# Moving weight loads of an attention to ScalarE's DMA queue, with the other queue's program unrolled

## The diff under test

The loads of groups 2 and 3 and the first three feed-forward pieces are issued by ACT, behind the same bodies as before, and no longer by SP. On SP the loops of both attentions become Python loops, so that counts are constants, and the `settle` calls between two waits (an increment of a semaphore) go. The load of group 1, the later feed-forward pieces and, in the second attention, all loads stay on SP.

```diff
         def sp_k(sp, a, tt):
             sp.wait_ge(s_k_lo, 2 * a + tt + 1)
-            settle(sp, s_passed_sp)
             sp.wait_ge(s_score, 4 * a)
-            settle(sp, s_passed_sp)
             sp.dma_start_transpose(kT[:, tt, :, :, :].rearrange("p a h k -> p (a h) k"),
...
         def sp_flip(sp, i, h):
             sp.wait_ge(s_pt_lo, 4 * i + h + 1)
-            settle(sp, s_passed_sp)
             sp.wait_ge(s_att, 2 * i - 1 + h // 2)
-            settle(sp, s_passed_sp)
             sp.dma_start_transpose(probsT[:, h, :, :, :, :].rearrange("p a t k q -> p (a t k) q"),
...
                     body(hg * B + b + 1, b, hg % 2, b + 1, hg % 2, extra, None,
                          hg + 1 if prepares and b == LOOK else None)
+                    if extra_load and b > SPLIT:
+                        extra_load(hg + 2, b - SPLIT - 1)
                 body(hg * B + B, B - 1, hg % 2, 0, (hg + 1) % 2, None, hg)
+                if extra_load:
+                    extra_load(hg + 2, 2)
...
                 def load_behind(i, group, which):
                     flips(i)
-                    sp.wait_ge(s_wlo, NP * (group - 1) + starts[which[-1] + 1])
-                    settle(sp, s_passed_sp)
-                    load(sp, group, which)
...
-                with sp.Fori(0, NG - 2) as hg:
-                    with sp.Fori(0, LOOK) as b:
+                for hg in range(0, NG - 2):
+                    for b in range(0, LOOK):
                         flips(hg * B + b + 1)
...
-                for n, last in enumerate((0, 2, 3)):
+                for n in range(3):
                     flips((NG - 2) * B + SPLIT + 2 + n)
-                    sp.wait_ge(s_wlo, NP * (NG - 1) + starts[last + 1])
-                    ternary.load(sp, n)
...
+            def extra_load(group, n):
+                last = (0, 2, 3)[n]
+                act.wait_ge(s_wlo, NP * (group - 1) + starts[last + 1])
+                if group < NG:
+                    load(act, group, ((0,), (1, 2), (3,))[n])
+                else:
+                    ternary.load(act, n)
...
-            groups(act, body, extra_split=extra_split, extra_last=extra_last if rms else None)
+            groups(act, body, extra_split=extra_split, extra_last=extra_last if rms else None,
+                   extra_load=extra_load if rms else None)
```

More of the change, by code:

```diff
@@ L389, in attention @@
         s_now = s.sem("now")
-        s_passed_sp = s.sem("passed_sp")
         s_mat, s_row, s_tops, s_prep, s_whi, s_wlo = (s.sem(n) for n in ("mat", "row", "tops", "prep", "whi", "wlo"))
@@ L1192, in prime, with groups @@
                 eng.sem_inc(sem, count)
-        def groups(eng, body, prepares=False, extra_look=None, extra_split=None, extra_last=None):
+        def groups(eng, body, prepares=False, extra_look=None, extra_split=None, extra_last=None, extra_load=None):
             for hg in range(NG - 1):
@@ L1294, in group_of @@
                 sp_tops(sp, hg + 1)
-                with sp.Fori(LOOK, SPLIT_END) as b:
+                for b in range(LOOK, SPLIT_END):
                     flips(hg * B + b + 2)
@@ L1299, in group_of @@
                     load(sp, hg + 2)
-                with sp.Fori(SPLIT_END, B) as b:
+                for b in range(SPLIT_END, B):
                     flips(hg * B + b + 2)
@@ L1311, in _ @@
             tail.sync(sp)
-            with sp.Fori(0, B - 1) as b:
+            for b in range(0, B - 1):
                 flips((NG - 1) * B + b + 2)
```

## What the kernel has to compute

```python
q = (hidden_states @ Wq).reshape(B, Sq, H, D)
k = (encoder_hidden_states @ Wk).reshape(B, Skv, H, D)
v = (encoder_hidden_states @ Wv).reshape(B, Skv, H, D)
q = rmsnorm(q, gq)
k = rmsnorm(k, gk)
scores = jnp.einsum('bqhd,bkhd->bhqk', q, k) * scale
attn = jax.nn.softmax(scores, axis=-1)
out = jnp.einsum('bhqk,bkhd->bqhd', attn, v)
return out.reshape(B, Sq, H * D) @ Wo
```

## The kernel as it stood

| | before |
|---|---|
| time, median of 3 runs | 2181.46 us (2181.14 to 2182.73) |
| profiled execution, its own time | 2180.06 us |
| its span | 2178.8 us |
| PE busy | 1995.8 us (92%) |
| DVE busy | 1528.7 us (70%) |
| ScalarE (ACT) busy | 1134.4 us (52%) |
| POOL busy | 757.2 us (35%) |
| DMA queue of SP (q1), share of 16 engines | 30.3% |
| mean granted TensorE clock | 0.971 |

### One profiled run, no edit

One profiled execution on the slowest core, in us unless ns is written; L12 is line 12 of the kernel. 1 busy time (PEld: TensorE's weight loads), 2 busy tenths in 40 slices (PEclk: granted clock), 3 DMA queues, 4 the chain that ended last, 5 costly groups with the idle time before them and its releaser, 6 DMA issues. The chain is left out here.

```text
span 2178.8 us, 37490 instructions
## 1 busy us (share of the span) xinstructions
PE 1995.8 (92%) x11876; PEld 1163.1 (53%) x11876; DVE 1528.7 (70%) x3525; ACT 1134.4 (52%) x2340; POOL 757.2 (35%) x1396
## 2 busy tenths in 40 slices
PE   2899999999999946999689999999998998999999
PEld 1455555555555522444466676667765554444444
DVE  7688788888877867999878687687667896221221
ACT  4566656656666766777635445444443686111211
POOL 1465555656555514565133333333333000000000
PEclk9899999999999977999799999999999999999999
DMA  4333443545443362000043434333433640000000
GB/s 178 97 83 88 113 73 73 117 87 83 101 114 73 74 188 92 0 0 0 16 102 59 103 63 105 55 61 59 85 59 59 150 110 27 11 10 20 3 16 19
DMA packets 368323, 153.97 MB, mean 71 GB/s; under 512 B 341986, under 2 KB 344034, under 8 KB 366626
## 3 DMA queue, kind: packets, MB, share of 16 engines
q1 hardware_dynamic: 368016, 151.99, 30.3%
q10 hardware_dynamic: 144, 0.00, 0.0%
HBM read 63.84 MB, written 4.21 MB: 31 GB/s over the span
## 5 line engine op out<-in xcount | busy, mean ns | idle before, releaser
L765 ACT ACTIVATE l0x_probs<-l0x_score,l0x_bias,l0x_gain_q 128x256 f32<-128x256 f32 x256 | 142.0, 564 | 163.3 <-DVE l0x_bias L900 162.8
L765 ACT ACTIVATE l1x_probs<-l1x_masked,l1x_bias 128x256 f32<-128x256 f32 x256 | 127.7, 500 | 149.5 <-DVE l1x_halves L934 89.0
L75 PE MATMUL l1x_proj<-l_xT,l1x_W 128*128 128x256 f16 x1536 | 180.5, 275 | 2.8 <-DVEq L1192 2.8
L75 PE MATMUL l0x_proj<-l_w,all_cT 128*128 128x512 f16 x768 | 179.3, 384 | 2.8 <-DVEq L1192 2.8
L1099 POOL TENSOR_SCALAR l1x_recip_up<-l1x_recip,l1x_mask_now 128x2 f32<-128x2 f32 x128 | 45.8, 358 | 383.3 <-DVE l1x_recip L915 274.2
L75 PE MATMUL l0x_out<-l_w,l0x_oT 128*128 128x512 f16 x768 | 177.3, 381 | 0.0
L75 PE MATMUL l1x_out<-l1x_W,l1x_oT 128*128 128x512 f16 x768 | 171.3, 380 | 0.0
L75 PE MATMUL l0x_proj<-l_w,l_xT 128*128 128x512 f16 x768 | 171.0, 379 | 0.0
L75 PEld LDWEIGHTS l1x_proj<-l_xT,l1x_W 128*128 128x128 f16 x1536 | 151.5, 99 | 34.9 <-issue 3.7
L934 DVE SCALAR_TENSOR_TENSOR l0x_halves<-l0x_probs,l0x_recip_up,l0x_halves 128x256 f16<-128x256 f32 x256 | 112.5, 481 | 49.1 <-POOL l0x_halves L1103 48.2
L1123 POOL TENSOR_TENSOR l0x_root<-l0x_variance,all_minus_half 128x4 f32<-128x4 f32 x128 | 137.1, 1071 | 10.7
(11 more groups left out here) (263 smaller groups left out, 4420.0 us busy)
## 6 DMA issues: line engine op xcount, KB each, us to landing
mid_stage<-in_gu_idxT SPq DMA_DIRECT2D x32, 344.0 KB, 4.9
mid_stage<-in_wq SPq DMA_DIRECT2D x8, 1024.0 KB, 5.3
mid_stage<-in_wo SPq DMA_DIRECT2D x8, 1024.0 KB, 9.2
mid_stage<-in_down_idxT SPq DMA_DIRECT2D x34, 128.0 KB, 2.6
all_x<-in_x SPq DMA_DIRECT2D x4, 1024.0 KB, 15.0
l_xT<-in_out_wT SPq DMA_DIRECT2D x4, 1024.0 KB, 13.8
out_x<-all_x SPq DMA_DIRECT2D x16, 256.0 KB, 2.0
mid_stage<-in_gate_wT SPq DMA_DIRECT2D x3, 1024.0 KB, 5.3
```

Of the source, the lines that this page charges most:

```text
L75: mm = pe.matmul(out, lhs(a, k), rhs(b, k), start=first and n == 0, stop=last and n == len(passes) - 1)
L765: ins = nc.scalar.activation(probs[:, h % 2, qt, :], src, ACT.Exp, bias=bias[:, h, qt:qt + 1], scale=gain_q[:, qt, h:h + 1] if rms else -1 ...
```

## A guess before measuring

The prediction took PE to bound both attentions, with its waits for turned halves within the change's reach. It summed 2181.5 - 7 + 2 = 2176.5 us, range 2167 to 2190 us.

## Timing with the edit

About level: a run takes 0.34% less time than it did.

The changed kernel takes 2174.53 us (median of 9 runs, 2171.61 to 2177.94) against 2181.46 us (9 runs, 2179.86 to 2185.0): a ratio of 0.9966, 95% interval 0.9956 to 0.9976, so about 6.9 us less. The profiled execution after took 2171.61 us, the fastest of the nine and 2.9 us under their median; that of before took 2180.06 us, 1.4 us under its own. So the pair of profiles shows some 1.5 us more gain than the medians.

A forecast was written before the change was run, and what follows sets the result against it.

The forecast's parts named there:

- 7 us gained: Both attentions, SP ahead of turns: two steps of 0.12 us, so 0.24 us in each of some 30 PE waits.
- 2 us lost: First attention: 1 MB loads in flight beside the next block's first turns, 0.25 us on each of nine.
- PE's waits for turned halves: Both attentions: what the change can reach, 15.8 us for k in the first, 21.7 us for probabilities in the second.
- Half of the 0.24 us ahead of a turn goes: SP, from the end of k's low half to its turn's issue: removing register arithmetic and settles saves 0.12 us.
- waits that were counted as lying inside the second attention: PE's waits for probabilities without the longest, which belongs to the stage's start: 15.9 us in 15 waits.
- The queue was not blocked by the loads before: SP's queue before: load out at 210.44 us, next turn at 218.24, with nothing in flight by then.
- A separate queue shares engines rather than waiting its turn: Loads on ACT's queue beside turns: reason given, with part of the delay meeting slack, for 0.25 us on each of nine.
- GpSimd's wait of 5.07 us at 88 us: POOL's wait behind the first full load, taken to show what a turn beside weights can cost.
- The load goes out behind the last exponential: ACT: load issued after the exponential ending at 216.16 us, so 1 MB is in flight beside the next block's first turns.

## Looking back

### Why the prediction came out right, and where its terms were off

The forecast was 2176.5 us, made of 7 us gained and 2 us lost; 2174.53 us was measured, 6.9 us less than the 2181.46 us before. **The main cause is the time from the end of VectorE's low half to the issue of the turn on SP, which fell from 163 to 28 ns in the median because two semaphore increments ahead of every turn went.** With SP's program written out and the increments gone, and every load left on SP's queue, the kernel took 2168.72 us against 2181.24 us, 12.5 us less. With the increments put back into that same program it took 2179.92 us against 2180.46 us. Of this gain the moved loads gave back about half: with everything changed, the kernel is 5.8 us slower than with every load left on SP's queue.

- *What bounds the stages: PE's waits for turned halves.* Right. They fell by 9.4 us in the two attentions in the profiled execution, whose span fell by 8.5 us. Eight increments put ahead of every turn of the changed kernel lengthened the reaction by 489 ns, and nothing else was changed; that cost 53.9 us.
- *Half of the 0.24 us ahead of a turn goes, 0.12 us, of register arithmetic and settles together.* The half was wrong: nearly all of it went. Over the 64 turns of k, from one of which the 0.24 us was read, the median fell from 236 to 28 ns; over the turns of probabilities it fell from 163 to 28 ns, and that this is close to 0.12 us is luck. The runs put the gain on the settles: 61 to 65 ns each (eight of them ahead of a turn made 517 ns of 28, two made 157), though the record of one is 17 ns. Writing the loops out gained nothing measurable by itself. The Trainium skill (Perfetto Trace Analysis, Per-engine timelines) says of an instruction that the sequencer handles alone that the profile reports only its execution; the wait ahead of it and the push of its semaphore update behind it are left out. The trace agrees: 17 ns shown, 61 ns paid.
- *7 us gained, two reactions in each of some 30 waits.* The mechanism was right and the size too small: 12.5 us. With SP's program alone changed, PE's waits for k in the first attention fell from 15.8 to 11.0 us and those for probabilities in the second from 21.7 to 16.5 us, 10.0 us together, where the profiled executions differ by 10.2 us. (Two of the waits that were counted as lying inside the second attention, 6.4 us of its 15.9, stand at its end.) With the reactions as measured, two of 0.135 us in each of 15 waits for probabilities and 0.135 and 0.21 us in each of 15 for k, the same count gives about 9 us, not far from the 10.2 us of the profiled executions; where the rest of the 12.5 us between the medians lies no trace shows.
- *The queue was not blocked by the loads before.* Right: with the program alone changed and the loads in the same queue as the turns, the first attention was at its shortest, 713.2 us.
- *2 us lost by loads in flight beside turns, 0.25 us on each of nine.* The size was too small: the change took 2174.53 us and the same program without moved loads 2168.72 us, 5.8 us. That the place of the loads in time is the cause is shown: held on ScalarE's queue until both turns of k had landed, they cost nothing measurable (2169.27 us). How a load delays the turn behind it is shown only in part. In the trace after, GpSimd went on 2.89 to 5.56 us after the issue of the first turn behind each of the nine loads, 3.1 us more in all than with the loads on SP's queue, where the first attention is 3.4 us shorter. But four turns of the nine, with the load alone beside them, landed in 2.74 to 3.20 us, where an undisturbed one takes 2.73; the three latest, 3.94 to 5.41 us, had a packet of a queue that the profile marks as instruction in flight too. With the loads on SP's queue, and landed by then, three of these nine turns had such an instruction packet beside them and landed in 3.56, 4.27 and 4.40 us. So how much of the 5.8 us is load and how much instruction packet stays open. With the loads moved but the settles kept the loss was 2.0 us with an interval of about 2 us either way; there too GpSimd was 4.1 us late in all and the first attention 4.0 us longer, so in the profiled executions a slower SP hid none of it, and why the medians differ stays open.
- *A separate queue shares engines rather than waiting its turn.* Borne out by moving the loads in time on ScalarE's queue. With a load sent out behind a turn of k that was still in flight, that turn landed in 6.1 us where an undisturbed one took 2.7, with no instruction packet beside it, and the kernel took 2198.42 us; with the loads held until both turns of k had landed it took 2169.27 us. The Trainium skill (DMA: Bandwidth & Descriptors, Queues, rings and completion order) states that SP and ACT own one ring each on the same 16 engines and that each engine goes round between rings packet by packet. The trace agrees in that the load's first packets started at 210.8 us, while the last data of that turn were still moved; the data ended by 211.0 us, and what came late was the turn's last packets, of 4 bytes, among the load's, from 212.6 to 214.2 us. With every load on SP's queue a turn issued 1.3 us ahead of a load landed in 2.7 us; but so did one issued 1.3 us ahead of a load on ScalarE's queue (2.75 us), so an advantage of the one queue as such is not shown. GpSimd's wait of 5.07 us at 88 us, read as the price of a turn beside weights, came from a turn in the same queue as the weights: it was issued at 83.47 us, and the last of 4 MB ahead of it landed at 87.55 us.
- *The load goes out behind the last exponential, at 216 us in the old trace's time.* Off: it went out while the exponentials ran, at 213.24 us, with the last of them ending at 214.73. It met the next block's first turn all the same.

So the two terms were both too small, 7 for 12.5 and 2 for 5.8 us, and by luck their errors took each other away in the sum: 5 us forecast, 6.9 measured. The change is one good step and one bad one. The runs add that the bad step turns neutral where the load is held to a gap between turns.

### What to carry to other kernels

On a queue that feeds the busiest engine, count the instructions between the last wait and the issue: a small one can cost several times what its record shows (here 61 ns for 17), and every block pays it again. A load on a second queue does not pass by the transfers of the first: here one in flight landed after 6.1 us instead of 2.7. So place it by what is in flight at that moment, or leave it where it stood behind the urgent transfer, if that cost nothing. When two parts of a change move the time in opposite ways, time each alone before keeping both.

### What the runs showed of the hardware that was not expected

- A semaphore increment on SP has a record of 17 ns and delays the next transfer by 61 ns (eight of them: 489 ns).
- A transfer is issued from ScalarE's queue ahead of activations that stand before it in the program: at 213.24 us, while the second of four exponentials ran, the last of which ended at 214.73 us.
- A 1 MB load put into the second queue 0.7 us after the issue of a turn made that turn land in 6.1 us instead of 2.7. Nine loads put there some 3 us ahead of a turn left it at 2.7 to 5.4 us.
- A single packet of 16 KB on a queue that the profile marks as instruction goes with a late turn: with no load in flight, two turns beside such a packet landed in 4.27 and 4.40 us instead of 2.73.
- After a wait of 3.44 us PE ran twelve products in 2.72 us and the next twelve of the kind in 1.47 us; the granted clock was 0.62 in that stretch.
